# Two pairs of layer 0 ahead of layer 1's attention in a two-layer cross-attention kernel

## What was changed

The attention of the loop becomes one sequence of 16 pairs: pairs 0 and 1 of layer 0 of batch b + 1, then the eight pairs of layer 1 of batch b, then pairs 2 to 7 of layer 0 of batch b + 1. The scores of the first two are issued inside the part that makes layer 1's queries. The value products of layer 0 are made for two pairs in every second step. Layer 1's output product moves from the fourth step of the next layer 0 to the end of the sequence, into another bank, with its input in a tile of its own; the five VectorE steps of x3 follow it, and the next context transposes wait for the first of them. The queue of SyncE issues the loads of batch b + 2 ahead of the store of batch b.

```diff
+        oT1 = sb("oT1", [P, DC, T])
...
         def v0_bank(i):
-            return pt[0:SK, 1, :] if i == 5 else ps[0:SK, (1, 2, 3, 3, 0)[i], :]
+            return (ps[0:SK, 1, :], ps[0:SK, 2, :], ps[0:SK, 3, :], ps[0:SK, 3, :], pt[0:SK, 1, :], pa[0:SK, 0, :])[i]
+        def pair_of(i, part):
+            if part == OPENING:
+                return 0, i
+            if part == CLOSING:
+                return 1, i
+            if i < AHEAD:
+                return 0, i
+            return (1, i - AHEAD) if i < AHEAD + PAIRS else (0, i - PAIRS)
...
# SyncE
+            next_inputs(1)
+            with sp.Fori(0, B - 2) as b:
+                next_inputs(b + 2)
+                store_rows(b)
+            store_rows(B - 2)
...
# TensorE
             def ctx_transpose(k, loop):
                 pe.wait_ge(s["ctx_in"], k * 16 + 16)
+                if loop:
+                    pe.wait_ge(s["x3_ready"], k)
...
             def wo1_product(b):
                 pe.wait_ge(s["o_sb"], b * 3 + 3)
                 for c in range(DC):
-                    last = pe.matmul(pa[0:T, 1, 0:D], oT[:, c, :], wo1[:, c, :], start=(c == 0), stop=(c == DC - 1))
+                    last = pe.matmul(ps[0:T, 3, 0:D], oT1[:, c, :], wo1[:, c, :], start=(c == 0), stop=(c == DC - 1))
...
+            def attention(part, b):
+                count = G if part == MIDDLE else PAIRS
+                for i in range(count):
+                    if part != OPENING and pair_of(i + AHEAD, part) == (1, HT):
+                        pe.wait_ge(s["q1_sb_act"], b + 1)
+                    if i + AHEAD < count:
+                        scores(i + AHEAD, part, b)
+                    if part == MIDDLE and i == 1:
+                        pe.wait_ge(s["v0_sb"], b * 6 + 11)
+                    if i >= 1:
+                        turn(i - 1, part, b)
+                    if part == MIDDLE and i == AHEAD + 1:
+                        pe.wait_ge(s["v0_sb"], b * 6 + 12)
+                    if part == MIDDLE and pair_of(i - 3, part) == (0, HT):
+                        pe.wait_ge(s["o_sb"], b * 3 + 3)
+                    if i >= 3 and i % 2 == 1 and pair_of(i - 3, part)[0] == 0:
+                        values0(i - 3, part, b)
+                        values0(i - 2, part, b)
+                    if i >= 3 and pair_of(i - 3, part) in ((1, 0), (1, 2), (1, 4), (1, 6)):
+                        values1(i - 3, part, b)
+                    if part != CLOSING and i >= count - 2:
+                        k = 0 if part == OPENING else b + 1
+                        if i == count - 2:
+                            pe.wait_ge(s["exped"], at(count - 1, part, b))
+                        kv1_proj(k, i - (count - 2))
+                if part != CLOSING:
+                    pe.wait_ge(s["exped"], at(count, part, b))
+                    kv1_proj(k, 2)
+                if part == MIDDLE:
+                    wo1_product(b)
+                turn(count - 1, part, b)
...
+                    values0(count - 2, part, b)
+                    wo0_product(k, 0)
             def rest(b, last_batch):
-                values0(PAIRS - 1, b)
+                values0(G - 1, MIDDLE, b - 1)
...
-                    last = pe.matmul(ps[0:T, 0, 0:D], hqT[:, j, :], f0w2[:, j, :], start=(j == 0), stop=(j == FC - 1))
+                    last = pe.matmul(pt[0:T, 0, 0:D], hqT[:, j, :], f0w2[:, j, :], start=(j == 0), stop=(j == FC - 1))
...
                 last.then_inc(s["xn2T_ready"], 1)
+                if not last_batch:
+                    pe.wait_ge(s["q0_sb"], b * 2 + 3)
+                    scores(0, MIDDLE, b)
...
                 last.then_inc(s["q1T_ready"], 1)
                 if not last_batch:
-                    pe.wait_ge(s["v0_sb"], b * 6 + 11)
+                    pe.wait_ge(s["v0_sb"], b * 6 + 10)
                     pe.wait_ge(s["q0_sb"], b * 2 + 4)
-                pe.wait_ge(s["q1_sb"], b + 1)
-                for p in range(AHEAD):
-                    scores(p, 1, b)
-                if not last_batch:
+                    scores(1, MIDDLE, b)
+                    pe.wait_ge(s["q1_sq"], b + 1)
                     v0_proj(b + 1, [5])
...
+                    pe.wait_ge(s["q1_sb"], b + 1)
...
# VectorE, end of the sequence
+                if part != CLOSING:
+                    k1_squares(k, 2)
+                    dve.wait_ge(s["k1_sq"], k * KT + KT)
+                    dve.tensor_scalar(krs[:, 1, :], krs[:, 0, :], 1.0 / DH1, RMS_EPS, ALU.mult, ALU.add)\
+                        .then_inc(s["k1_var"], 1)
+                if part == MIDDLE:
+                    for n in range(5):
+                        x3_step(n, b)
...
# VectorE, in rest(): after q0_copy(b + 1, 1), after the rotation, after the squares of the query
+                    row_max(0, MIDDLE, b)
...
+                    row_sum(0, MIDDLE, b)
...
+                    row_max(1, MIDDLE, b)
...
# GpSimd, in rest()
+                if not last_batch:
+                    attention(MIDDLE, b, 0, 1)
                 pool.wait_ge(s["q1_var"], b + 1)
...
-                for n in range(3):
+                part = CLOSING if last_batch else MIDDLE
+                for n in range(2):
                     query_root(n)
-                attention(b, 1, pairs=range(0, 1))
+                attention(part, b, 1 if part == MIDDLE else 0, 2)
+                query_root(2)
+                attention(part, b, 2, 3)
                 query_root(3)
```

More of the change, by code:

```diff
@@ L221, in v0_bank, with at @@
         def v0_bank(i):
-            return pt[0:SK, 1, :] if i == 5 else ps[0:SK, (1, 2, 3, 3, 0)[i], :]
-        def pair_at(p, layer, b):
-            return b * G + (layer * PAIRS + p)
+            return (ps[0:SK, 1, :], ps[0:SK, 2, :], ps[0:SK, 3, :], ps[0:SK, 3, :], pt[0:SK, 1, :], pa[0:SK, 0, :])[i]
+        OPENING, MIDDLE, CLOSING = range(3)
+        def pair_of(i, part):
[6 more added lines that the diff above has]
+            return (1, i - AHEAD) if i < AHEAD + PAIRS else (0, i - PAIRS)
+        def at(i, part, b):
+            return i if part == OPENING else b * G + (PAIRS + i)
         @block.sync
@@ L266, in _, with next_inputs, store_rows @@
             load_w(stage[0][:], A["f1w2"].rearrange("(c p) n -> p c n", p=P), "f1w2_in")
[L268 to L275, removed]
-                sp.dma_start(x3_dram[b], x3[:]).then_inc(s["x3_out"], 16)
-            with sp.Fori(0, B - 1) as b:
-                batch(b, False)
+            def next_inputs(k):
+                sp.wait_ge(s["cT_ready"], k * DC)
+                load_ctx(k)
+                sp.wait_ge(s["xn0_ready"], k)
+                sp.wait_ge(s["xbo_ready"], k)
+                load_x(k)
+            def store_rows(b):
+                sp.wait_ge(s["x3_ready"], b + 2)
+                sp.dma_start(x3_dram[b], x3[:]).then_inc(s["x3_out"], 16)
+            next_inputs(1)
[3 more added lines that the diff above has]
+            store_rows(B - 2)
             x3_rows = x3_dram.rearrange("b t d -> t b d")
@@ L291, in _ @@
             load_rows(EARLY, B - CH)
-            batch(B - 1, True)
+            store_rows(B - 1)
             sp.wait_ge(s["x3_out"], 16 * B + 16)
@@ L364, in q0_proj, with scores @@
                 last.then_inc(s["q0_ready"], 1)
-            def scores(p, layer, b, first=False):
-                if p >= 2 or (layer == 0 and not first):
-                    pe.wait_ge(s["exped"], pair_at(p - 1, layer, b))
+            def scores(i, part, b):
+                layer, p = pair_of(i, part)
+                if part != OPENING or i >= 2:
+                    pe.wait_ge(s["exped"], at(i - 1, part, b))
                 for n in range(2):
@@ L376, in scores, with turn, values0 @@
                         q, k = q1[r:r + 64, h // 8, h % 4, :], kT1[r:r + 64, h // 8, :]
-                    last = pe.matmul(ps[0:T, 2 * (p % 2) + n, 0:S], q, k, start=True, stop=True)
+                    last = pe.matmul(ps[0:T, 2 * (i % 2) + n, 0:S], q, k, start=True, stop=True)
                 last.then_inc(s["scores"], 1)
-            def turn(p, layer, b, follows=False):
+            def turn(i, part, b):
                 for n in range(2):
-                    pe.wait_ge(s["normed"], 2 * pair_at(p, layer, b) + n + 1)
-                    if p >= 1 or follows:
-                        pe.wait_ge(s["pT_odd" if n else "pT_even"], pair_at(p, layer, b))
+                    pe.wait_ge(s["normed"], 2 * at(i, part, b) + n + 1)
+                    if part != OPENING or i >= 1:
+                        pe.wait_ge(s["pT_odd" if n else "pT_even"], at(i, part, b))
                     for t in range(KT):
                         last = pe.transpose(pt[0:SK, n, t * T:(t + 1) * T],
-                                            prob(p, n)[:, t * SK:(t + 1) * SK], ident[0:T, 0:T])
+                                            prob(i, n)[:, t * SK:(t + 1) * SK], ident[0:T, 0:T])
                     last.then_inc(s["pT"], 1)
-            def values0(p, b):
```

(181 more changed lines are left out.)

87 lines of the change are left out of this document (26 added, 61 removed).

## What the kernel has to compute

```python
x = x + xattn0(layernorm(x), ctx)   # 16 heads of 64: softmax(q k^T / 8) v, then @ Wo + bo
x = x + ffn0(layernorm(x))          # 256 -> 1024 -> 256, ternary weights, conv over 3 rows, silu
x = x + xattn1(layernorm(x), ctx)   # 16 heads of 16: q and k RMS-normed and rotated
x = x + ffn1(layernorm(x))          # 256 -> 1024 -> 256, uint8 activations, int8 weights
```

## The kernel as it stood

| | |
|---|---|
| median of 3 runs (2645.09 to 2654.72) | 2646.24 us |
| profiled execution: own time, span | 2644.65, 2642.9 us |
| busy: PE, DVE, ACT, POOL | 2440.2 (92%), 1683.3 (64%), 1587.9 (60%), 1594.1 (60%) us |
| granted TensorE clock, mean | 0.98 |
| start of the transposes of xn (L525), two batches in a row | 1014.59 and 1090.35 us |
| row maximum of a pair (L957), mean | 937 ns |
| exponential of one head, layer 1 (L726), mean | 666 ns |

### One profiled run, no edit

The page is one execution under the profiler, slowest core; times in us unless marked ns, Lnnn a source line. Parts: engine busy times, 40 slices in busy tenths (PEclk is TensorE's granted clock), DMA queues, the critical chain, the costliest instruction groups (busy, mean ns, idle before and its releaser), DMA issues.

```text
span 2642.9 us, 59390 instructions
## 1 busy us (share of the span) xinstructions
PE 2440.2 (92%) x18926; PEld 1807.0 (68%) x18926; DVE 1683.3 (64%) x4474; ACT 1587.9 (60%) x4337; POOL 1594.1 (60%) x1846
## 2 busy tenths in 40 slices
PE   7999999999999999999999999999999999999577
PEld 5677776667777666777766667777666777766335
DVE  6666665666566666666665666666566666666674
ACT  4665565666556666655665665566566655666444
POOL 2666666666556656666675666667666665665505
PEclk9999999999999999999999999999999999999699
DMA  4000000000000000000000000000000000000201
GB/s 158 7 10 9 9 9 9 9 6 3 9 9 9 9 9 9 0 9 9 9 9 9 9 0 9 9 9 9 9 9 0 9 9 9 9 9 10 50 0 56
DMA packets 34519, 36.95 MB, mean 14 GB/s; under 512 B 2804, under 2 KB 32964, under 8 KB 34500
## 3 DMA queue, kind: packets, MB, share of 16 engines
q1 hardware_dynamic: 34500, 36.71, 4.7%
HBM read 29.36 MB, written 7.34 MB: 14 GB/s over the span
## 4 chain that ended last, share of the span: by engine, by line
POOL 53%; issue 33%; PE 8%; DVE 2%; ACT 1%; POOLq 1%; DMA 0%; DVEq 0%; ACTq 0%; SPq 0%
POOL prob L1371 14%; POOL f1w_room L1371 13%; POOL krs L1394 9%; POOL qrs L1412 4%; POOL room L1386 3%; POOL room L1383 2%; POOL room L1389 2%; POOL st L1360 2%; POOL room L1397 2%; PE ps L377 1%; PE pt L387 1%; PE ps L309 1%; PE ps L623 1%; POOL xbo L1364 1%; POOL st L1359 1%
## 5 line engine op out<-in xcount | busy, mean ns | idle before, releaser
L957 DVE TENSOR_REDUCE nmx<-ps 112x2 f32<-112x750 f32 x512 | 479.9, 937 | 301.7 <-PE ps L377 301.5
L1371 POOL TENSOR_TENSOR prob<-prob,rinv 112x375 f32<-112x375 f32 x512 | 405.0, 813 | 193.3 <-DVE rinv L971 187.8
L1371 POOL TENSOR_TENSOR f1w_room<-f1w_room,rinv 112x375 f32<-112x375 f32 x512 | 403.8, 812 | 100.5 <-DVE rinv L971 94.0
L687 ACT ACTIVATE room<-ps 128x375 f32<-128x375 f32 (+2 forms) x512 | 246.5, 494 | 291.4 <-PE ps L309 291.4
L687 ACT ACTIVATE probT<-pt 125x336 f32<-125x336 f32 x512 | 231.1, 451 | 175.5 <-PE pt L387 172.3
L377 PE MATMUL ps<-kT,q 64*112 64x375 f32 x1024 | 235.7, 549 | 88.9 <-ACT prob L726 54.2
L948 DVE COPY probT<-pt 125x336 f32<-125x336 f32 x512 | 253.7, 495 | 89.6 <-PE pt L387 83.6
L387 PEld LDWEIGHTS pt<-ident,prob 112*125 112x125 f32 x1536 | 202.2, 197 | 137.1 <-issue 72.4
L387 PEld LDWEIGHTS pt<-ident,f1w_room 112*125 112x125 f32 x1536 | 195.5, 189 | 115.3 <-issue 40.5
L1394 POOL TENSOR_TENSOR krs<-krs,nhalf 125x48 f32<-125x48 f32 x32 | 256.9, 8029 | 0.0
L387 PE MATMUL pt<-ident,prob 112*125 112x112 f32 x1536 | 251.3, 300 | 0.0
(11 more groups left out here) (240 smaller groups left out, 5171.9 us busy)
## 6 DMA issues: line engine op xcount, KB each, us to landing
ctok<-in_ctx SPq DMA_DIRECT2D x32, 375.0 KB
xin<-in_x SPq DMA_DIRECT2D x32, 112.0 KB, 5.3
x_rows<-x SPq DMA_DIRECT2D x32, 112.0 KB, 1.9
out<-probT SPq DMA_DIRECT2D x8, 448.0 KB, 3.2
room<-x_rows SPq DMA_DIRECT2D x1, 2576.0 KB, 13.9
stage<-in_f1w SPq DMA_DIRECT2D x2, 1024.0 KB, 5.4
stage<-in_wk SPq DMA_DIRECT2D x1, 1024.0 KB, 8.4
stage<-in_wv SPq DMA_DIRECT2D x1, 1024.0 KB, 10.8
```

The costliest lines, as they stand in the source:

```text
L687: return act.activation(dst, src, ACT.Copy)
L957: top = dve.tensor_reduce(nmx[:, g:g + 2], ps[0:T, i:i + 2, 0:S], AX_X, ALU.max, negate=True)
L1371: pool.tensor_tensor(prob(p, n), prob(p, n), rinv[:, g:g + 1].to_broadcast([T, S]), ALU.mult).then_inc(s["normed"], 1)
```

## Expected

TensorE was taken to bound the loop, idling 3.44 us per batch at the start of layer 1's attention; 1.5 us stay and 1.9 us go, times 31 batches 59 us, giving 2588 us, range 2548 to 2632 us.

## Measured

The kernel now needs 3.6% less time.

| | before | after |
|---|---|---|
| median (4 runs each, side by side) | 2649.11 us | 2553.01 us |
| profiled span | 2642.9 us | 2553.8 us |
| ratio, 95% interval | | 0.9635, 0.961 to 0.9659 |
| busy DVE, ACT, POOL | 1683.3, 1587.9, 1594.1 us | 1706.3, 1589.2, 1593.9 us |
| usual time of a batch in the loop | 75.74 us | 73.08 us |

The kernel became 3.65% faster. A batch time is the distance between two successive starts of the transposes of xn in TensorE's timeline. The first group shows TensorE in one undisturbed batch after the change (start, duration, instruction, count, [idle before, releaser]); its waits answer to those of the earlier trace rows.

What follows compares the result with a forecast made beforehand.

Steps and rivals of the forecast that it cites:

- 1.9 us per batch: TensorE's waits where layer 0's feed-forward gives over to layer 1's attention: 1.9 of 3.44 us go, 59 us over 31 batches.
- The scores of two layer-0 pairs cover the waits of 0.54 us (transposed rows) and 0.81 us (masked queries).: Start of layer 1's attention: next batch's scores, 0.8 us each, fill TensorE's 0.54 and 0.81 us waits.
- 1.5 us of waiting stays: Layer 1's attention: about 0.9 us stays at the fourth scores, 0.4 us at the fifth, 0.2 us further on.
- The exponentials of before are late because of GpSimd's inverse roots.: Start of layer 1's attention: the first exponential waits 1.78 us for GpSimd's roots; the early layer-0 pairs need no root.
- Value products by two pairs save a few tenths at most.: Layer 0's value products: made by two pairs they keep their count and may save a few tenths of a us.
- Every batch takes the same time.: The loop: the saving of 1.9 us was multiplied by 31 batches, with no batches of differing length considered.
- Layer 1's sum, moved to just ahead of the next context transposes, adds no wait, with about 1 us of room.: Before the context transposes: addition ready near 1064.3, TensorE there at 1065.24, about 1 us of room, no new wait.
- The prediction's way to a slower kernel: Sum delays the context's low half, start waits move to later exponentials: 0.7 us more per batch, 2668 us; slower: chance 0.06.

## Afterwards

### Why the prediction came out right, and what it missed

The prediction was 2588 us with a range of 2548 to 2632 us; 2553 us lies inside, near its fast end. It took 1.9 us per batch off; the usual batch lost 2.66 us, and another 14 us came from batches that are longer than the usual one, which the prediction did not have.

The main cause is that TensorE, which bounds the loop, waits less at the start of layer 1's attention. Its five waits there, 3.44 us per batch, became two with 1.38 us, which is 2.06 of the 2.66 us by which the usual batch went from 75.74 to 73.08 us; 0.54 us more are layer 0's value products, now made for two pairs at a time. Runs that put the pieces back show it: with the first two layer-0 pairs put behind the rotation of the queries again, the batch took 73.97 us, and with their scores also waiting for the masked queries 74.70 us. So issuing these two pairs early is worth 0.89 us, and having pairs whose scores need no masked queries 0.73 us. The Trainium skill, Perfetto Trace Analysis, section Optimization Strategy, says of the gaps on the engine one optimizes for to find what blocks it and then to make those dependencies start sooner, or complete faster. This trace agrees: the first exponential of the attention starts 2.3 us behind the transposes of xn where it started 7.0 us behind them, and both waits of 0.54 and 0.81 us are gone from TensorE's timeline.

- **The scores of two layer-0 pairs cover the waits of 0.54 us (transposed rows) and 0.81 us (masked queries).** Right. No idle time stands at either place any more.
- **1.5 us of waiting stays: 0.9 us at the fourth scores, 0.4 us at the fifth and 0.2 us further on.** Nearly right in sum, turned round in parts: usually 0.46 us at the fourth and 0.92 us at the fifth, 1.38 us together, and none further on in the attention. The fourth scores wait for the second pair's exponentials, as foreseen. The larger wait is behind a layer-1 pair, whose maximum needs a scaling step of 0.34 us more and whose exponentials take 0.66 instead of 0.57 us each.
- **The exponentials of before are late because of GpSimd's inverse roots.** This step failed. The profile named GpSimd for the 1.78 us that ScalarE idled, but the timeline of VectorE in before shows what ended last: the first row maximum starts at 1020.03 and its scaling at 1021.10, ScalarE at 1021.55. GpSimd's three roots start at 1019.57 and take 2.96 us together, so the first is done near 1020.6, and the scaling, which needs it too, had only the row maximum to wait for.

```profile
1020.03 0.94 DVE L957 TENSOR_REDUCE nmx<-ps 112x2 f32<-112x750 f32 x1 [0.54 <-PE ps L377]
1021.10 0.33 DVE L964 TENSOR_SCALAR nmx<-nmx,qrs 112x1 f32<-112x1 f32 x2
```

```profile
1019.57 2.96 POOL L1412 TENSOR_TENSOR qrs<-qrs,nhalf 112x4 f32<-112x4 f32 x3 [5.83 <-DVE qrs L1160]
```

  With the first exponential made to wait for the root again, in the kernel with the first two pairs in the old places, the batch grew by only 0.25 us (73.97 to 74.22), while the wait for the masked queries was worth 0.73 us. What held the exponentials was mainly the late scores. The step carries no term of the prediction's sum, so the forecast did not suffer by it.
- **Value products by two pairs save a few tenths at most.** Named but left out of the sum, and too small. With one pair per step again the batch took 73.62 us, 0.54 us more or 16 us in 30 batches, and the kernel 2567.9 us instead of 2553.0 us. Two back to back take 1.30 us instead of twice 0.73 us at each of three places, which gives about 0.5 us. Why the second group starts cheaper than one behind transposes or scores was not tried.
- **Every batch takes the same time.** This was taken for granted, and it failed. In before 12 of the first 30 batches were 1.1 to 4.1 us longer, 23.3 us in all, in after 4 with 8.9 us: 14 us of the gain. Each long batch has a stretch of low granted clock that begins at the waits (0.54 as the mean over 8.9 us in one of them, with spans of 2 us at 0.50, the lower level of 1.2 GHz). With before's waits filled by unused transposes, no batch of 30 was long and the kernel took 2634.8 us, 12.7 us less than before beside it, although the usual batch grew from 75.74 to 76.10 us. So the idle time in the waits costs twice, once by itself and once by the clock. How often the clock falls does not follow from the sum of the waits, though: with the first two pairs in the old places, and 2.34 us of waits, 1 batch of 30 was long; with their scores also behind the masked queries 4 of 30; and with the filled waits, where 1.50 us of waits are left, none. These are counts of one profiled run each. The Trainium skill, TensorE: Matmul & The Clock Gate, section What's actually happening, says that a hardware block sets the clock "based on how busy the PE has been recently". The trace agrees, with 7.08 us busy in the 10.10 us ahead of a fall, none of whose single waits is over 0.89 us.
- **Layer 1's sum, moved to just ahead of the next context transposes, adds no wait, with about 1 us of room.** Right: the addition ends 1.3 us before the transposes, and they follow without idle time. The prediction's way to a slower kernel, 0.7 us more per batch by the sum, did not show. But this stands on the order of SyncE's queue, which the prediction left out: with the store ahead of the next loads the kernel took 2762.8 us in its one run, and TensorE waited 165.1 us for the context.

Beside the early issue (0.89 us) and the scores that need no masked queries (0.73 us) the change gives 1.04 us per batch. Of these 0.54 us are the value products. The other 0.5 us lie between the transposes of xn and the fifth scores: 12.32 us in before, 11.85 us in the kernel with the first two pairs in the old places and behind the masked queries, with the same matmuls. There the first maxima need no scaling and the exponentials take 0.57 instead of 0.66 us each; the first root is ready ahead of the first row maximum in both timelines. How much of the 0.47 us is the scaling and how much the exponentials was not tried.

### What to carry to other kernels

Where one stage waits on a short serial chain and the next batch's work has no such chain, put two steps of that work into the waits, and start their maxima and exponentials there too, not only their matmuls. Scores that did not wait for the masked queries brought 0.73 us per batch here; the first pair's scores, maximum and exponentials started ahead of the queries' rotation brought 0.89 us more. What the earlier scores would give without the earlier maxima and exponentials was not tried. A wait that needs several semaphores is checked against the timeline of every engine that it names: the profile put 1.78 us to GpSimd, and the wait for its root, put back, cost 0.25 us. Time the loop by its usual batch and count the long ones apart; a median mixes the two, and the ten runs of before beside the experiments lay between 2640.6 and 2657.6 us.

### What was not expected of the hardware

- Where TensorE had only waits of 0.4 to 0.9 us each, 3.4 us per batch, the granted clock still fell to about half for several microseconds in 12 of 30 batches, each time at these waits. With 1.4 us of waits it fell in 4 of 30, and with work added to before's waits, 1.5 us of them left, in none of 30.
- Adding 20 transposes per batch that compute nothing made the kernel before 0.5% faster (2647.6 to 2634.8 us).
- Twelve value matmuls behind other work took 0.73 us from start to next start, twelve more right behind them 0.57 us (1.30 less 0.73).
